# Loading, converting and turning the adjacency between the steps of the first layer's preparation

## The chip, the cores and the metric

The kernel runs on one core of one Trainium2 chip. Times are device microseconds (us) of one execution. The engines are named as in the profile: PE (TensorE; PEld is its weight load), DVE (VectorE), ACT (ScalarE), POOL (GpSimd) and SP (SyncE), whose queue starts the DMA transfers. Each engine runs its own list of instructions in order and waits for the others on semaphores.

## The reference, cut to what matters

Four layers over a graph of N = 4096 nodes with 512 features; `adj` is a 4096 x 4096 int32 matrix of zeros and ones. The first layer is an attention with 8 heads of 64:

```python
Wh = jnp.einsum('ni,hio->hno', x, W)
f1 = jnp.einsum('hno,ho->hn', Wh, a1)
f2 = jnp.einsum('hno,ho->hn', Wh, a2)
e = jax.nn.leaky_relu(f1[:, :, None] + f2[:, None, :], ALPHA)
e = jnp.where(adj[None] > 0, e, NEG)
attn = jax.nn.softmax(e, axis=-1)
h = jnp.einsum('hnm,hmo->hno', attn, Wh)
...
x = _layernorm(x + _L0_gnn_ref(x, adj, L0_gnn_W, L0_gnn_a1, L0_gnn_a2), axis=-1)
```

Two more attention layers and a last layer follow, all with the same `adj`.

## The kernel before

The program is a row of stages, each a block with its own semaphores: `load_adjacency` (L63), then for the three attention layers `prepare` (L213) and `attend`, then the last layer. Between two stages all engines meet at a barrier, the semaphores of the old stage are freed, and POOL sets each semaphore of the new one to one (`start_at_one`).

**load_adjacency** brings the 64 MiB of `adj` once into SBUF as `mask`, a tile of 128 x 16 x 4096 int16 that holds the transposed matrix, one byte for each edge: 0 or -1. The low and the high byte of a word belong to two neighbouring chunks of 128 nodes. It runs 32 times, in two buffers: SP loads 128 rows (2 MiB) into `raw` (L96), DVE compares them with zero and makes bf16 zeros and minus ones in `one` (L104, 4096 columns), PE turns them in 32 blocks of 128 x 128 (L129) into four PSUM banks, and one bank is written to the bytes of `mask` by DVE (L108), three by ACT (L116). The next load of a buffer waits for the conversion that reads it.

**prepare** of layer 0 (number 0, `ln` false) goes over the 4096 rows of x in NG = 8 steps of G = 4 chunks of 128. Ahead of the steps it loads `w_sb` and the attention vectors (L350, L354), DVE makes `wa` of them (L380, L383), and the rows of step 0 are turned and scored. In a step g, each engine has its own order:

- SP: load the x rows of step g + 3 (L310), store the values of the four chunks (L332), each when POOL has made its low half, and in the middle the f1 row of step g + 1 (L327).
- PE: `turn` the x rows of step g + 1 (L610), `products` 0 and 1 (L633, four float32 contractions of 128 x 512 a chunk, into `pW`, one of four PSUM banks), `scores` of step g + 1 (L618), products 2 and 3, `columns` of step g + 1 (L626).
- DVE: `factors` (six small instructions, L427 to L435), `values` of chunks 0 and 1 (L443 and twice L447, which reads `pW`), `f1_rows` of step g + 1 (L419), values of chunks 2 and 3.
- ACT: copies of the turned rows (L527), the exponential `rho` (L546), and for each chunk `high` (L552), the float16 high half of the values.
- POOL: for each chunk the low half, `vh<-vf,vh` (L593), a subtraction over 128 x 1040.

Behind the steps stands a chain of small instructions from `kmax` (L481) to `rowf` (L586) that needs all chunks. Then comes `attend`, whose first transfers are `f1b` (L723) and `val` (L727), which read what the preparation stored.

How the products wait for their bank:

```python
def products(r, b, c):
    pe.wait_ge(v_ready[c], ONE + 3 * (2 * r + b))
    for kc in range(KC):
        last = nc.tensor.matmul(pW[c][:, :], xT[:, b, c, kc, :], w_sb[:, kc, :],
                                start=kc == 0, stop=kc == KC - 1)
    last.then_inc(wx_done, 1)
```

## Time and profile before

| | |
|---|---|
| median of 3 runs | 4701.59 us (4701.49 to 4703.75) |
| the profiled execution | 4706.49 us |
| its span, first to last instruction | 4704.2 us |
| busy in the span | PE 85%, DVE 82%, PEld 76%, ACT 69%, POOL 5% |
| HBM | read 242.35 MB, written 118.42 MB, 77 GB/s over the span |
| the two stages that the change touches | 4.1 to 420.8 us of the span |

The profiled execution took 4.9 us more than the median. The span is cut into 40 slices of 118 us on the page. In the first two the DMA engines are busy 8 and 7 tenths and move 336 and 271 GB/s while PE is at 4 tenths; in the third and the fourth DMA falls to 3 and 2 tenths and PE rises to 9. Busy time of an engine is the time in which it runs instructions. "Idle before" is time in which it stood still ahead of such an instruction, with what ended it.

### The profile page before, as it was taken

What the parts mean: (1) busy time and instruction counts of PE and PEld (TensorE: products, weight loads), DVE (VectorE), ACT (ScalarE), POOL (GpSimd) and SP (SyncE); (2) the same over time, 40 slices, a digit from 0 to 9 for tenths busy, and PEclk for the clock granted to TensorE, in tenths of its full rate; (3) what the DMA queues carried; (4) which work ended last, traced back from release to release, by engine and by line L of the source; (5) the groups of instructions that cost most, each with busy time, mean ns of one, the idle gap of its engine ahead of it and who ended that gap; (6) DMA issues with size and microseconds to landing.
All of it is one profiled execution on the core that took longest, in us unless ns stands there. A gap on an engine that the chain in (4) does not pass through costs nothing. (4 is left out here: it accounts for less than half of the span.)

```text
span 4704.2 us, 202397 instructions
## 1 busy us (share of the span) xinstructions
PE 3996.1 (85%) x86306; PEld 3575.9 (76%) x86306; DVE 3875.3 (82%) x6033; ACT 3248.5 (69%) x2323; POOL 225.5 (5%) x104
## 2 busy tenths in 40 slices
PE   4497999999999687999999999768799999999580
PEld 4345999998989644989989899733799999999350
DVE  5535999999999896999999999897677777777657
ACT  5435999999999544999999999643556555555422
POOL 0032000000000032000000000024000000000000
PEclk7698999999999898999999999989899999999785
DMA  8732101111011163011110111154101010100525
GB/s 336 271 139 93 41 27 36 40 36 40 27 36 31 58 230 131 27 36 36 36 45 27 36 36 36 27 193 162 55 18 49 18 49 18 54 13 9 203 105 214
DMA packets 260148, 361.40 MB, mean 77 GB/s; under 512 B 79200, under 2 KB 177504, under 8 KB 251904
## 3 DMA queue, kind: packets, MB, share of 16 engines
q1 hardware_dynamic: 255872, 352.42, 22.0%
q10 hardware_dynamic: 4224, 8.39, 0.5%
q8 instruction: 21, 0.34, 0.0%
q14 instruction: 31, 0.25, 0.0%
HBM read 242.35 MB, written 118.42 MB: 77 GB/s over the span
## 5 line engine op out<-in xcount | busy, mean ns | idle before, releaser
L779 ACT ACTIVATE y<-f1b,f 128x2048 int8<-128x2048 f32 (+1 forms) x1536 | 2492.2, 1707 | 104.0 <-DVE w L841 72.2
L930 PE MATMUL acc<-val,S 128*128 x40960 | 1844.9, 202 | 54.0 <-issue 14.0
L930 PE MATMUL acc<-val,T 128*128 x40960 | 1783.1, 200 | 1.3 <-ACT T L786 1.3
L930 PEld LDWEIGHTS acc<-val,S 128*128 128x128 bf16 x40960 | 1655.5, 99 | 106.2 <-issue 90.6
L930 PEld LDWEIGHTS acc<-val,T 128*128 128x128 bf16 x40960 | 1625.0, 99 | 1.9 <-issue 1.6
L819 DVE TENSOR_TENSOR y<-y,mask 128x1024 int32<-128x1024 int32 (+1 forms) x768 | 799.0, 1040 | 37.1 <-ACT y L779 37.0
L786 ACT ACTIVATE T<-w,ndelta 128x2048 bf16<-128x2048 int8 (+1 forms) x192 | 328.4, 1710 | 542.8 <-PE acc L930 362.0
L826 DVE TENSOR_SCALAR S<-y,beta 128x2048 bf16<-128x2048 int16 (+1 forms) x768 | 507.6, 661 | 186.0 <-PE acc L930 185.7
L830 DVE TENSOR_SCALAR T<-y,beta 128x2048 bf16<-128x2048 int16 (+1 forms) x768 | 508.0, 661 | 126.3 <-PE acc L930 125.7
L826 DVE TENSOR_SCALAR S<-w,beta 128x2048 bf16<-128x2048 int16 (+1 forms) x768 | 505.8, 659 | 0.3 <-PE acc L930 0.2
L841 DVE TENSOR_SCALAR w<-y 128x1024 int32<-128x1024 int32 (+1 forms) x768 | 456.9, 595 | 0.0
L830 DVE TENSOR_SCALAR T<-w,beta 128x2048 bf16<-128x2048 int16 (+1 forms) x576 | 380.4, 660 | 6.8
L593 POOL TENSOR_TENSOR vh<-vf,vh 128x1040 f16<-128x1040 f32 (+1 forms) x96 | 224.4, 2346 | 3064.7 <-ACT vh L552 3064.5
L633 PE MATMUL pW<-w_sb,xT 128*128 128x512 f32 x768 | 352.8, 614 | 0.0
L633 PEld LDWEIGHTS pW<-w_sb,xT 128*128 128x128 f32 x768 | 148.5, 198 | 188.3 <-issue 188.3
L552 ACT ACTIVATE vh<-vf 128x1040 f16<-128x1040 f32 (+1 forms) x96 | 104.2, 1085 | 218.7 <-DVE vf L447 215.7
L447 DVE TENSOR_TENSOR vf<-pW,rho 128x512 f32<-128x512 f32 x192 | 123.1, 682 | 88.7 <-PE pW L633 88.5
L940 PE MATMUL acc<-ident_bf 128*128 128x2 bf16 x384 | 18.7, 166 | 199.9 <-DVE part L863 138.4
L610 PE MATMUL pT<-ident,x 128*128 128x128 f32 x384 | 66.8, 331 | 142.5 <-DVE x L189 84.8
L129 PE MATMUL adj_turned<-ident_bf,adj_one 128*128 128x128 bf16 x1024 | 101.7, 289 | 100.9 <-DVE adj_one L104 100.9
L129 PEld LDWEIGHTS adj_turned<-ident_bf,adj_one 128*128 128x128 bf16 x1024 | 94.4, 136 | 107.9 <-issue 71.1
L940 PEld LDWEIGHTS acc<-ident_bf 128*128 128x128 bf16 x384 | 14.1, 99 | 207.1 <-issue 144.6
(144 smaller groups left out, 1791.2 us busy)
## 6 DMA issues: line engine op xcount, KB each, us to landing
adj_raw<-in_adj SPq DMA_DIRECT2D x32, 2048.0 KB, 9.8
values<-vh SPq DMA_DIRECT2D x64, 520.0 KB, 2.7
val<-values SPq DMA_DIRECT2D x64, 520.0 KB, 3.9
f1b<-f_rows SPq DMA_DIRECT2D x32, 1024.0 KB, 5.3
attended<-part SPq DMA_DIRECT2D x48, 512.0 KB, 3.3
values<-vh SPq DMA_DIRECT2D x32, 516.0 KB, 2.7
val<-values SPq DMA_DIRECT2D x16, 1032.0 KB, 5.4
x<-in_x SPq DMA_DIRECT2D x16, 1024.0 KB, 6.0
```

Source lines behind the costliest of these rows:

```text
L129: last = nc.tensor.transpose(turned[b][g][:, c, :], one[b][:, j:j + P], ident_bf[:, :])
L447: nc.vector.tensor_tensor(vf[s][:, :, k, 0:D], pW[c][:, :].rearrange("p (h o) -> p h o", h=H), rho[:, c, k, :].rearrange("p (h o) -> p h o ...
L552: nc.scalar.activation(vh[s][:, :, :, 0, :], vf[s][:, :, :, :], ACT.Copy).then_inc(high_ready[s], 1)
L593: nc.gpsimd.tensor_tensor(vh[s][:, :, :, 1, :], vf[s][:, :, :, :], vh[s][:, :, :, 0, :], ALU.subtract)\
L633: last = nc.tensor.matmul(pW[c][:, :], xT[:, b, c, kc, :], w_sb[:, kc, :], start=kc == 0, stop=kc == KC - 1)
L779: nc.scalar.activation(sign_byte[k][:, 1 - byte, :], f1b[s][:, 0, :], ACT.Sign, bias=f12[:, U * jq + 2 * k + byte, bass.ds(H + h, 1)]).the ...
L786: nc.scalar.activation(T[1][:, :], low_byte[(PAIRS - 1) % 2], ACT.Relu, scale=ndelta[:, U * jq + u, bass.ds(h, 1)])\
L819: nc.vector.tensor_tensor(z, z, mask32[:, PAIRS * jq + k, bass.ds(ib * (IB // 2), IB // 2)], ALU.bitwise_and)\
L826: nc.vector.tensor_scalar(S[b][:, :], words, 256.0, beta[:, U * jq + u, 0, bass.ds(h, 1)], ALU.is_ge, ALU.mult).then_inc(s_ready[b], 1)
L830: nc.vector.tensor_scalar(T[b][:, :], words, 0.0, beta[:, U * jq + u, 1, bass.ds(h, 1)], ALU.is_lt, ALU.mult).then_inc(t_ready[b], 1)
L841: nc.vector.tensor_scalar(w[k % 2][:, :].bitcast(I32), y[k][:, :].bitcast(I32), 8, -16711936, ALU.logical_shift_left, ALU.bitwise_and).the ...
L930: last = nc.tensor.matmul(acc[:, c // CPB, at:at + D1], M[u % 2][:, c * P:(c + 1) * P], val[:, U * jq + u, v0:v0 + D1], start=False, stop= ...
```

## The change

`load_adjacency` goes, and a new `load_and_prepare` takes the place of it and of `prepare` for layer 0. `prepare` stays for layers 1 and 2.

The adjacency comes in 64 units of half a row block: 128 rows x 2048 columns, 1 MiB, in three buffers `raw`. A unit holds 8 pairs of neighbouring chunks. DVE's `adj_place(t)` makes of unit t `even` (the even chunks, -256 where there is an edge) and `odd` (the odd chunks, 255 where there is one), 1024 columns each, and ahead of that adds the `odd` of unit t - 1 to its `even`. The sum is 0, -256, 255 or -1, which as int16 has the bytes that `mask` wants. PE's `adj_turn(t)` turns the sum of unit t - 1 in 8 blocks into one PSUM bank, and ACT's `adj_keep(t)` copies that bank as int16 into `mask`. So there are 512 turned blocks in place of 1024, DVE runs three instructions of 1024 columns for a unit (192 in all) in place of one of 4096 and one of 1024 for a row block (64 in all), and ACT copies 64 banks in place of 96.

Eight units (`BEFORE`) stand ahead of the steps, and seven (`SLOTS`) are spread over each of the 8 steps, at the same seven places on SP, DVE, PE and ACT. The steps are written out and not looped. x has one buffer instead of two and is loaded two steps ahead; `pW` has two banks instead of four; `wa_tmp` lies in the second `vf`, so `wa` is made in eight instructions of 1024 columns in place of four of 2048. POOL's work, the chain behind the steps, and everything from `attend` on are unchanged.

```diff
-def load_adjacency(nc, adj, mask, ident_bf):
...
+def load_and_prepare(nc, lay, number, x_in, w, a_src, a_dst, v_dram, f1_dram, cols, ident, adj, mask, ident_bf):
...
+    NG = NC // G
+    QH = NC // 4
+    UNITS = 2 * NC
+    SLOTS = 7
+    BEFORE = UNITS - SLOTS * NG
+    RAWS = 3
...
+        x = sb("x", [P, G, F], F32)
...
+        pW = [ps(f"pW{c}", [P, F], F32) for c in range(2)]
...
+        raw = [sb(f"adj_raw{b}", [P, QH, 2, P], I32) for b in range(RAWS)]
+        even = [sb(f"adj_even{b}", [P, QH, P], BF16) for b in range(2)]
+        odd = sb("adj_odd", [P, QH, P], BF16)
+        words = [ps(f"adj_words{b}", [P, QH, P], BF16) for b in range(2)]
...
+        def edges_at(t):
+            r, h = t // 2, t % 2
+            return adj[r * P:(r + 1) * P, h * (N // 2):(h + 1) * (N // 2)]
+
+        def words_at(t):
+            r, h = t // 2, t % 2
+            return mask[:, h * QH:(h + 1) * QH, r * P:(r + 1) * P]
+
+        def slot(g, k):
+            return BEFORE + SLOTS * g + k
...
+            def load(g):
+                if g > 0:
+                    sp.wait_ge(turned, ONE + G * g)
+                sp.dma_start(x[:, :, :], x_v[g]).then_inc(x_loaded, 16)
+
+            def adj_load(t):
+                sp.dma_start(raw[t % RAWS][:, :, :, :].rearrange("p q k j -> p (q k j)"), edges_at(t)).then_inc(adj_loaded[t % RAWS], 16)
+
+            def adj_reload(t):
+                if t + RAWS < UNITS:
+                    sp.wait_ge(adj_split[t % RAWS], ONE + 2 * (t // RAWS) + 2)
+                    adj_load(t + RAWS)
...
+            def store_values(g, c):
+                sp.wait_ge(low_ready[c % 2], ONE + 2 * g + c // 2 + 1)
+                sp.dma_start(v_v[G * g + c], vh[c % 2][:, :, :, :, :].rearrange("p h k s d -> p (h k s d)"))\
+                    .then_inc(v_stored[c % 2], 16)
+
+            def step(g):
+                adj_reload(slot(g, 0))
+                if g + 2 < NG:
+                    load(g + 2)
+                adj_reload(slot(g, 1))
+                store_values(g, 0)
+                adj_reload(slot(g, 2))
+                store_values(g, 1)
+                adj_reload(slot(g, 3))
+                if g + 1 < NG:
+                    store_f1(g + 1)
+                adj_reload(slot(g, 4))
+                store_values(g, 2)
+                adj_reload(slot(g, 5))
+                store_values(g, 3)
+                adj_reload(slot(g, 6))
...
+            for kc in range(KC):
+                sp.dma_start(w_sb[:, kc, :].rearrange("p (h o) -> p h o", h=H), w[kc]).then_inc(w_loaded, 16)
+            for k, a in enumerate((a_src, a_dst)):
+                sp.dma_start(a_bc[:, k, :], a.partition_broadcast(P)).then_inc(a_loaded, 16)
+            load(0)
+            for t in range(RAWS):
+                adj_load(t)
+            for t in range(BEFORE // 2):
+                adj_reload(t)
+            load(1)
+            for t in range(BEFORE // 2, BEFORE):
+                adj_reload(t)
+            store_f1(0)
+            for g in range(NG):
+                step(g)
+            sp.wait_ge(f1_stored, ONE + 16 * NG)
+            for b in range(2):
+                sp.wait_ge(v_stored[b], ONE + 16 * (NC // 2))
+
...
+            for kc in range(KC):
+                if kc:
+                    dve.wait_ge(wa_step, ONE + 3 * kc)
+                nc.vector.tensor_tensor(wa_tmp, w_sb[:, kc:kc + 1, :].to_broadcast([P, 2, F]), a_bc, ALU.mult)\
+                    .then_inc(wa_step, 1)
+                dve.wait_ge(wa_step, ONE + 3 * kc + 1)
+                nc.vector.tensor_reduce(wa[:, kc, :].rearrange("p (k h) -> p k h", k=2),
+                                        wa_tmp.rearrange("p k (h o) -> p k h o", h=H), AX.X, ALU.add)\
+                    .then_inc(wa_step, 2)
...
+            def adj_place(t):
+
+                if t > 0:
+                    u = t - 1
+                    dve.wait_ge(adj_split[u % RAWS], ONE + 2 * (u // RAWS) + 2)
+                    nc.vector.tensor_tensor(even[u % 2][:, :, :], even[u % 2][:, :, :], odd[:, :, :], ALU.add)\
+                        .then_inc(adj_joined, 1)
+                if t < UNITS:
+                    b = t % RAWS
+                    dve.wait_ge(adj_loaded[b], ONE + 16 * (t // RAWS) + 16)
+                    if t >= 2:
+                        dve.wait_ge(adj_turned[t % 2], ONE + t // 2)
+                    nc.vector.tensor_scalar(even[t % 2][:, :, :], raw[b][:, :, 0, :], 0.0, -256.0, ALU.is_gt, ALU.mult)\
+                        .then_inc(adj_split[b], 1)
+                    if t > 0:
+                        dve.wait_ge(adj_joined, ONE + t)
+                    nc.vector.tensor_scalar(odd[:, :, :], raw[b][:, :, 1, :], 0.0, 255.0, ALU.is_gt, ALU.mult)\
+                        .then_inc(adj_split[b], 1)
...
+                nc.vector.tensor_copy(vf[s][:, :, :, D:D + 1],
+                                      rho[:, c, :, :].rearrange("p k (h o) -> p h k o", o=1)).then_inc(v_ready[c], 1)
+                dve.wait_ge(wx_done, ONE + G * g + c + 1)
+                for k in range(2):
+                    nc.vector.tensor_tensor(vf[s][:, :, k, 0:D], pW[c % 2][:, :].rearrange("p (h o) -> p h o", h=H),
+                                            rho[:, c, k, :].rearrange("p (h o) -> p h o", o=1).to_broadcast([P, H, D]), ALU.mult)\
+                        .then_inc(v_ready[c], 1)
...
+            def step(g):
+                adj_place(slot(g, 0))
+                factors(g)
+                adj_place(slot(g, 1))
+                dve.wait_ge(rho_ready, ONE + g + 1)
+                values(g, 0)
+                adj_place(slot(g, 2))
+                values(g, 1)
+                adj_place(slot(g, 3))
+                if g + 1 < NG:
+                    f1_rows(g + 1)
+                adj_place(slot(g, 4))
+                values(g, 2)
+                adj_place(slot(g, 5))
+                values(g, 3)
+                adj_place(slot(g, 6))
+
+            for t in range(BEFORE):
+                adj_place(t)
+            f1_rows(0)
+            for g in range(NG):
+                step(g)
...
+            def adj_keep(t):
+                if t >= 1:
+                    u = t - 1
+                    act.wait_ge(adj_turned[u % 2], ONE + u // 2 + 1)
+                    nc.scalar.activation(words_at(u), words[u % 2][:, :, :], ACT.Copy).then_inc(adj_kept[u % 2], 1)
...
+            def step(g):
+                if g + 1 < NG:
+                    rows_out(g + 1)
+                adj_keep(slot(g, 0))
+                factors(g)
+                adj_keep(slot(g, 1))
+                high(g, 0)
+                adj_keep(slot(g, 2))
+                high(g, 1)
+                adj_keep(slot(g, 3))
+                if g + 1 < NG:
+                    scores_out(g + 1)
+                adj_keep(slot(g, 4))
+                high(g, 2)
+                adj_keep(slot(g, 5))
+                high(g, 3)
+                if g + 1 < NG:
+                    columns_out(g + 1)
+                adj_keep(slot(g, 6))
+
...
+            def products(g, c):
+                if c >= 2:
+                    pe.wait_ge(v_ready[c - 2], ONE + 3 * (g + 1))
+                else:
+                    pe.wait_ge(v_ready[c + 2], ONE + 3 * g)
+                for kc in range(KC):
+                    last = nc.tensor.matmul(pW[c % 2][:, :], xT[:, g % 2, c, kc, :], w_sb[:, kc, :],
+                                            start=kc == 0, stop=kc == KC - 1)
+                last.then_inc(wx_done, 1)
+
+            def adj_turn(t):
+                if t >= 1:
+                    u = t - 1
+                    pe.wait_ge(adj_joined, ONE + u + 1)
+                    pe.wait_ge(adj_kept[u % 2], ONE + u // 2)
+                    for q in range(QH):
+                        last = nc.tensor.transpose(words[u % 2][:, q, :], even[u % 2][:, q, :], ident_bf[:, :])
+                    last.then_inc(adj_turned[u % 2], 1)
+
+            def step(g):
+                if g + 1 < NG:
+                    turn(g + 1)
+                adj_turn(slot(g, 0))
+                products(g, 0)
+                adj_turn(slot(g, 1))
+                products(g, 1)
+                adj_turn(slot(g, 2))
+                if g + 1 < NG:
+                    scores(g + 1)
+                adj_turn(slot(g, 3))
+                products(g, 2)
+                adj_turn(slot(g, 4))
+                products(g, 3)
+                adj_turn(slot(g, 5))
+                if g + 1 < NG:
+                    columns(g + 1)
+                adj_turn(slot(g, 6))
+
+            turn(0)
+            for t in range(BEFORE // 2):
+                adj_turn(t)
+            pe.wait_ge(wa_step, ONE + 3 * KC)
+            scores(0)
+            columns(0)
+            for t in range(BEFORE // 2, BEFORE):
+                adj_turn(t)
...
-        load_adjacency(nc, adj, mask, ident_bf)
...
-        prepare(nc, eight, 0, x, None, False, w0, *flat, None, v_dram, f1_dram, cols, ident)
+        load_and_prepare(nc, eight, 0, x, w0, *flat, v_dram, f1_dram, cols, ident, adj, mask, ident_bf)
```

On DVE, inside a step of the first preparation. Before, from the end of `factors` over the values of chunks 0 and 1 (the ISA and REGISTER_ALU rows compute and hold waits):

```order
L434 SCALAR_TENSOR_TENSOR rem<-kexp,f 128x4x8
L435 REGISTER_ALU
L435 SCALAR_TENSOR_TENSOR rem<-kexp,f2low 128x4x8
L441 ISA
L443 COPY vf_0<-rho 128x16
L445 REGISTER_ALU
L447 TENSOR_TENSOR vf_0<-pW_0,rho 128x8x64 x2
L443 COPY vf_0<-rho 128x16
L445 REGISTER_ALU
L447 TENSOR_TENSOR vf_0<-pW_0,rho 128x8x64 x2
```

And of after, the same piece on DVE (line numbers are those of the new file):

```order
L360 SCALAR_TENSOR_TENSOR rem<-kexp,f 128x4x8
L361 SCALAR_TENSOR_TENSOR rem<-kexp,f2low 128x4x8
L328 TENSOR_TENSOR adj_even_0<-adj_even_0,adj_odd 128x1024
L335 TENSOR_SCALAR adj_even_0<-adj_raw_0 128x1024
L339 TENSOR_SCALAR adj_odd<-adj_raw_0 128x1024
L369 COPY vf_0<-rho 128x16
L373 TENSOR_TENSOR vf_0<-pW_0,rho 128x8x64 x2
L328 TENSOR_TENSOR adj_even_0<-adj_even_0,adj_odd 128x1024
L335 TENSOR_SCALAR adj_even_0<-adj_raw_0 128x1024
L339 TENSOR_SCALAR adj_odd<-adj_raw_0 128x1024
L369 COPY vf_0<-rho 128x16
L373 TENSOR_TENSOR vf_0<-pW_0,rho 128x8x64 x2
```

Three instructions on the adjacency now stand ahead of each chunk's values, and three behind.

On PE, a step of the preparation before:

```order
L631 ISA
L633 MATMUL pW_0<-w_sb,xT 128x512 x8
L615 REGISTER_ALU
L616 REGISTER_ALU
L618 MATMUL pR<-xT,wa 16x512 x4
L633 MATMUL pW_0<-w_sb,xT 128x512 x8
L623 REGISTER_ALU
L626 MATMUL pC<-ident,frows 128x16 x4
```

And a step on PE after:

```order
L525 MATMUL pT_0<-ident,x 128x128 x16
L559 MATMUL adj_words_0<-ident_bf,adj_even_0 128x128 x8
L549 MATMUL pW_0<-w_sb,xT 128x512 x4
L559 MATMUL adj_words_0<-ident_bf,adj_even_0 128x128 x8
L549 MATMUL pW_0<-w_sb,xT 128x512 x4
L559 MATMUL adj_words_0<-ident_bf,adj_even_0 128x128 x8
L532 MATMUL pR<-xT,wa 16x512 x4
L559 MATMUL adj_words_0<-ident_bf,adj_even_0 128x128 x8
```

Eight turned blocks of the adjacency now stand between any two parts of the step, and each eight wait for a join of DVE.

On SP, the transfers of a step after (before, a step had one load of x, four stores of values and one of f1, and none of the adjacency):

```order
L255 DMA adj_raw_0<-in_adj 128x2048 x2
L252 DMA x<-in_x 128x4x512
L255 DMA adj_raw_0<-in_adj 128x2048
L268 DMA values<-vh_0 128x2080
L255 DMA adj_raw_0<-in_adj 128x2048
L268 DMA values<-vh_0 128x2080
L255 DMA adj_raw_0<-in_adj 128x2048
L264 DMA f_rows<-f1out 8x512
L255 DMA adj_raw_0<-in_adj 128x2048
L268 DMA values<-vh_0 128x2080
```

Seven loads of the adjacency now share SP's queue with the step's stores, and stand behind their waits.

## Rows read from the trace of the kernel before

**Rows 1.** Busy time by stretch; columns: stretch, length, engines, PEclk, DMA share, GB/s

```profile
4.00:208.00 204.00, 101.66 (x1024) 94.43 (x1024) 112.58 (x64) 111.69 (x112) 0.00 (x0) 0.71 0.86 329
208.00:228.00 20.00, 0.04 (x1) 0.04 (x1) 9.21 (x5) 0.00 (x0) 0.00 (x0) 0.50 0.71 184
228.00:402.00 174.00, 165.55 (x503) 75.83 (x504) 65.30 (x146) 58.06 (x86) 60.44 (x29) 0.97 0.34 123
402.00:422.00 20.00, 5.39 (x14) 2.25 (x12) 8.90 (x19) 3.50 (x5) 6.31 (x4) 0.68 0.31 113
```

**Rows 2.** Groups by line, 4 to 422 us: busy us, mean ns, idle before

```profile
L633 PE MATMUL pW<-w_sb,xT 128*128 128x512 f32 x256 | 115.2, 604 | 0.0
L129 PE MATMUL adj_turned<-ident_bf,adj_one 128*128 128x128 bf16 x1024 | 101.7, 289 | 100.9 <-DVE adj_one L104 100.9
...
L116 ACT ACTIVATE mask<-adj_turned 128x1024 bf16 x96 | 91.2, 1028 | 18.1 <-PE adj_turned L129 17.9
L104 DVE TENSOR_SCALAR adj_one<-adj_raw 128x4096 bf16<-128x4096 int32 x32 | 73.4, 2294 | 48.4 <-DMA adj_raw<-in_adj 48.1
L593 POOL TENSOR_TENSOR vh<-vf,vh 128x1040 f16<-128x1040 f32 x32 | 66.7, 2086 | 342.5 <-ACT vh L552 342.4
```

**Rows 3.** Timeline of PE in the preparation: start, length, line, count

```profile
239.99 7.03 PE L633 MATMUL pW<-w_sb,xT 128*128 128x512 f32 x16
...
261.76 0.59 PE L633 MATMUL pW<-w_sb,xT 128*128 128x512 f32 x1
```

**Rows 4.** Groups by shape, DVE, the whole span: busy us, mean ns, idle before

```profile
L841 DVE TENSOR_SCALAR w<-y 128x1024 int32<-128x1024 int32 x512 | 349.9, 683 | 0.0
...
L880 DVE TENSOR_TENSOR part<-part,rden 128x1024 f32<-128x1024 f32 x48 | 58.6, 1220 | 0.1
...
L958 DVE TENSOR_TENSOR mask<-own,loops 128x256 int16<-128x256 int16 x16 | 3.3, 285 | 0.0
```

**Rows 5.** Timeline, one meeting of POOL and DVE in the first preparation

```profile
260.22 2.09 POOL L593 TENSOR_TENSOR vh<-vf,vh 128x1040 f16<-128x1040 f32 x1 [1.34 <-ACT vh L552]
260.42 1.92 DVE L427 TENSOR_SCALAR shifted<-f 128x32 f32 x1 [1.46 <-ACT f L540]
...
262.26 0.17 DVE L428 TENSOR_SCALAR shifted<-f 128x32 f32 x1
```

**Rows 6.** Timeline, POOL and DVE meeting in the preparation of layer 1

```profile
1684.22 6.31 POOL L593 TENSOR_TENSOR vh<-vf,vh 128x1040 f16<-128x1040 f32 x2 [5.04 <-ACT vh L552]
1684.23 2.28 DVE L398 TENSOR_TENSOR x<-o,x 128x2048 f32<-128x2048 f32 x1
...
1686.43 2.08 DVE L427 TENSOR_SCALAR shifted<-f 128x32 f32 x1
```

**Rows 7.** Timeline of PE in the adjacency stage, two row blocks

```profile
104.90 3.59 PE L129 MATMUL adj_turned<-ident_bf,adj_one 128*128 128x128 bf16 x32 [2.09 <-DVE adj_one L104]
...
117.49 1.96 PE L129 MATMUL adj_turned<-ident_bf,adj_one 128*128 128x128 bf16 x32 [2.68 <-DVE adj_one L104]
```

**Rows 8.** Timeline, the starts of the two stages

```profile
4.11 0.97 SPq L96 DMA_DIRECT2D adj_raw<-in_adj  x2
...
201.06 2.86 ACT L116 ACTIVATE mask<-adj_turned 128x1024 bf16 x3 [0.20 <-PE adj_turned L129]
208.07 3.04 SPq L350 DMA_DIRECT2D w_sb<-in_L_gnn_W  x4
...
218.64 2.29 DVE L380 TENSOR_TENSOR wa_tmp<-w_sb,vf 128x2048 f32<-128x2048 f32 x1 [10.44 <-DMA vf<-in_L_gnn_a]
```

**Rows 9.** Timeline, from the last values to the first transfer of the attention

```profile
406.44 1.29 DVE L447 TENSOR_TENSOR vf<-pW,rho 128x512 f32<-128x512 f32 x2 [0.93 <-PE pW L633]
...
420.76 0.35 SPq L723 DMA_DIRECT2D f1b<-f_rows  x1
```

**Rows 10.** Busy time of one stretch in the preparation of layer 1, columns as rows 1

```profile
1680.00:1700.00 20.00, 18.77 (x61) 8.36 (x61) 19.61 (x38) 10.21 (x15) 8.96 (x4) 1.00 0.66 239
```

**Rows 11.** DMA issues, 4 to 422 us: size of each, median us to landing

```profile
x<-in_x SPq DMA_DIRECT2D x8, 1024.0 KB, 6.3
```

264 lines of the change are left out of this document (205 added, 59 removed).

## The prediction

> **What bounds the kernel now.** I read the table of 40 slices first. DMA is high and PE low in the first two slices, and the other way round in the next two. So I cut the start of the span into stretches [rows 1]. From 4 to 208 us, the adjacency, the DMA engines are busy 86% of the time at 329 GB/s, DVE works 113 of 204 us, ACT 112, PE 102. From 228 to 402 us, the steps of the first preparation, PE works 165.6 of 174 us, at a granted clock of 0.97, DVE only 65, ACT 58, and DMA is busy 34%. Between them lie 20 us in which nothing but the weights is loaded and `wa` is made. Two stages with different limits thus stand one behind the other: first the transfers, then PE.
>
> The groups confirm it [rows 2]. DVE's conversions L104 stood idle for 48 us waiting for a load, and PE's turned blocks L129 waited 101 us for those conversions. The products L633 waited for nothing. The attention starts with its first transfer at 420.8 us [rows 9]. All that the change can move lies ahead of it, and what follows is the same program. So I compute when that transfer starts after the change.
>
> **The start.** The first stage gets 43 semaphores in place of 10. Before, 10 of them let the first transfer go at 4.1 us, and freeing 10 and setting up 36 took from 203.9 (the end of ACT's last copies) to 208.1, 4.2 us [rows 8]. The merged stage's first transfer therefore lies between 4.1 and 8.3 us; I take 7. The weights and vectors land 10.6 us behind it, as from 208.07 to 218.64 [rows 8]: 17.6. Making `wa` took DVE 9.2 us [rows 1], and eight halves cost about the same: 27. DVE touches no adjacency until then. Three units have arrived meanwhile, and the load flow stands still. This stretch is a price of the order chosen, since the old stage began converting at once.
>
> **The eight units ahead.** The reload behind unit 0 goes out at about 28.5 and lands 6.3 us later, as the x loads of the same 1 MiB do [rows 11]: 34.8. Four more units and one x load follow at 1.05 MB by 329 GB/s, 3.2 us each: 50.8. With the last unit's instructions the steps begin at 53 us.
>
> **A step, by each resource.** Seven units, four chunks.
>
> - Transfers: 7 x 1.049 MB of adjacency, 1.049 MB of x, 4 x 0.532 MB of values, together 10.5 MB. At the rate of the adjacency stage, 329 GB/s, that is 32 us; if the engines never rested, 329/0.86 = 382 GB/s, it is 27.5 [rows 1].
> - PE: a step takes 21.8 us, from 239.99 to 261.76 [rows 3]. The 56 turned blocks cost 61 ns each at full clock (1.96 us for 32) and 112 ns at half clock (3.59 us) [rows 7]: 3.4 or 6.3 us. Sum 25.2 us at 2.4 GHz.
> - ACT: seven copies at 1.03 us [rows 2] and 58/8 = 7.3 us of the old work [rows 1]: 14.5. ACT hides it.
> - DVE: each unit costs two comparisons of 1024 int32 and one bf16 sum of 1024. The comparisons are between 0.57 (a quarter of L104's 2.29 [rows 2]) and 0.68 us (L841 [rows 4]). The trace has no such sum. A float32 one of this size takes 1.22 us, an int16 one of 256 columns 0.285 [rows 4]. The smaller type points to about 0.69, the nearer row in kind, and 1.22 is the other end. I take 2.07 us for a unit, bounds 1.8 and 2.6: 14.5 for seven. The old work of a step is four times 1.29 [rows 9] and small parts, some 7.5 us. Sum 22.
>
> **What DVE and POOL cost each other.** In the first preparation L427, of 0.17 us by nature as its twin L428 shows, took 1.92 because POOL's subtraction had begun 0.20 us earlier; both ended together [rows 5]. In the second preparation a DVE sum of two SBUF tiles took its normal 2.28 us and POOL's two subtractions, 2.09 each [rows 2], took 6.31 instead, and then L427 took 2.08 [rows 6]. So either one holds the other up for a whole instruction. Before, this fell mostly on idle DVE time. In a merged step a place with three large DVE instructions stands right behind each chunk's values, when ACT needs 1.1 us for the high half and POOL 2.1 behind it. Each of the four subtractions then stops DVE once, by up to 2.09 us: up to 8.4, taken as 7. DVE needs 29 us a step, bounds 22 and 34.
> The Trainium skill, "SBUF — State Buffer", section "SBUF: two separate sides", speaks against this change: DVE and GpSimd share a port pair as an exclusive lock held for the whole instruction, which a DVE instruction takes if it runs in a two-port mode or has two SBUF inputs. The trace agrees. By the rule all three instructions of a unit take part, and the step is the one just summed; had the rows been chance, DVE's share would be 22 us, the transfers alone would set 32, and the whole would come out some 8 us lower.
>
> **The new waits.** PE turns a unit only when DVE has joined it, and the products, scores and columns of the step are queued behind. Walked through by the durations above, PE is ready for each part before DVE asks for it. The tightest place is the step's edge: last join, rows of x turned, products 0, about 8 us on PE against 7 to 9 on DVE. With two banks `pW`, products 2 wait for values 0, which DVE has finished two places earlier: nothing. On SP a reload behind a store waits for POOL's low half, about 3.3 us behind the values, while the unit whose buffer it wants is split 2 to 4 us behind them: up to 1 us later, and a unit is wanted again three places on, 13 us against 6.3 to land [rows 11]: hidden. If DVE paused less, this cover would go first.
>
> **The sum.** Transfers 32, DVE 29, PE 25 lie close, and every step all three wait for each other in a fixed order. The largest is 32, and I add 1 us for waits that don't fall together: 33 us a step, 264 for eight. The tail from the last values to the attention's first transfer was 420.76 - 407.73 = 13.0 [rows 9]. The last place, about 4 us with its stop, lies inside it, so 9 follow the steps. Together 53 + 264 + 9 = 326 us against 420.8: 95 us less. The profiled execution took 4706.5, which gives 4611.7; it stood 4.9 above the median, so 4607 for the median. Formula: 62 us + 8 steps, and each microsecond of a step is 8 in the result.
>
> **Rival 1: the units pack better.** DVE's 29 us set the step and the transfers run near 382 GB/s, for three buffers are always in flight where two were. Steps of 29 to 31.4: 4575 to 4594. For it: DMA share fell to 86% only where a load waited for a conversion. Against: stores and loads share one queue with waits in it.
>
> **Rival 2: DVE is dearer.** The sum of bf16 at 1.22 us, comparisons that read every other 128 columns slower than contiguous ones, and a full stop at each subtraction: 34 and above; with PE's banks coming late, 35 to 40 us: 4623 to 4663. For it: none of the three instructions has its own row. Against: rows 4 price the types close to it.
>
> **Rival 3, slower than before: PE at half clock.** PE would be busy 25 of 33 us, with holes ahead of each group of turned blocks. In the adjacency stage PE was busy 50% in bursts between holes of 2 to 3 us and was granted 0.71 of its clock; in the packed preparation 0.97 [rows 1, 7]. At 1.2 GHz throughout a step is 2 x 21.8 + 6.3 = 50 us: 62 + 400 = 462 us, 41 more than now, 4743. The turning point is a step of 44.9 us. Against it: at half clock PE has no holes left and would be dense again, and in the second preparation PE busy 94% kept 1.00 [rows 10]. A part of each step at 1.2 GHz is likely and fits in 33.
> The Trainium skill, "TensorE: Matmul & The Clock Gate", section "HAM oscillation — how this bites in real kernels", describes this: a kernel that waits for data between groups drops to half rate and starts every group cold. By that the whole would be the 4743 above.
>
> **Rival 4: the overlap doesn't happen.** A wait that chains load, split, turn and store in every place would give steps of 40 to 45: 4663 to 4703.
>
> **How the numbers follow.** The forecast, steps of 31.4 to 35 us (4594 to 4623): 0.50. Rival 1: 0.17. Rival 2: 0.21. Rival 4: 0.07, of which 0.02 within 0.2%. Rival 3: 0.05. The range leaves out the upper end of rival 2, rivals 3 and 4, and what lies below steps of 29.7: 4580 to 4650. A difference under 0.2% (9.4 us) can't be told from none. Faster 0.93, same 0.02, slower 0.05.
>
> **What the profile of after would show.** The first transfer of the attention at about 326 us; the first comparison of the adjacency at 27; step starts some 33 us apart; in the steps DMA busy about 83%, DVE about 85% with comparisons or sums of 2 us where they meet POOL, PE 76% or more at a clock near 0.9; ACT's copies near 1 us. Wrong would be: sums at 1.2 us, comparisons waiting for loads in most places, a clock near 0.5 in the steps, products waited for by DVE, or any change behind the attention's start.

## The result and the profile after

| | before | after |
|---|---|---|
| median of 4 runs each | 4702.67 us (4701.49 to 4706.73) | 4568.74 us (4567.74 to 4572.79) |
| ratio | | 0.9714, 95% interval 0.9699 to 0.9728 |
| the profiled execution | 4706.49 us | 4567.74 us |
| its span | 4704.2 us | 4565.9 us |
| first transfer of the attention | 420.76 us [rows 9] | 286.77 us |

The change makes the kernel 133.9 us faster. The forecast was 4607 us, the range 4580 to 4650: the time lies 38 us below the one and 11 us below the other. The prediction was right on the direction, and wrong on the size and on what holds a step.

Busy time by stretch in the profile of after; columns as in [rows 1]. The stretches are the start, the units ahead of the steps, one step, seven steps, and the last step:

```profile
6.00:28.00 22.00, 3.77 (x16) 3.00 (x16) 9.70 (x9) 3.67 (x5) 0.00 (x0) 1.00 0.84 263
28.00:49.00 21.00, 13.35 (x76) 7.19 (x77) 14.41 (x24) 7.36 (x9) 0.00 (x0) 0.95 0.89 341
133.00:161.00 28.00, 25.47 (x123) 13.85 (x122) 25.50 (x41) 14.45 (x19) 9.68 (x5) 0.93 0.99 382
49.00:245.00 196.00, 177.29 (x838) 95.22 (x836) 173.57 (x282) 101.03 (x126) 65.60 (x27) 0.94 0.97 370
245.00:273.00 28.00, 20.60 (x83) 10.07 (x80) 25.05 (x38) 10.60 (x12) 9.93 (x4) 0.82 0.78 291
```

Where [rows 1] had DMA at 86% beside a half idle PE, and then PE at 95% beside an idle DMA, the 196 us of the steps have both: PE busy 90%, DVE 89%, DMA 97% at 370 GB/s.

The landmarks, in the timeline of after (start, length, engine, line): the first weights, the first comparison, the first sum inside the steps, `products` 0 of two steps in a row, the first instruction behind the steps, the first transfer of the attention:

```profile
6.36 3.67 SPq L289 DMA_DIRECT2D w_sb<-in_L_gnn_W  x4
...
28.05 0.68 DVE L335 TENSOR_SCALAR adj_even<-adj_raw 128x1024 bf16<-128x1024 int32 x1
...
49.82 0.67 DVE L328 TENSOR_TENSOR adj_even<-adj_even,adj_odd 128x1024 bf16<-128x1024 bf16 x1
...
136.40 3.65 PE L549 MATMUL pW<-w_sb,xT 128*128 128x512 f32 x8
...
277.16 1.00 DVE L404 TENSOR_REDUCE kmax<-kexp 128x16 f32<-128x512 f32 x1
...
286.77 0.34 SPq L1109 DMA_DIRECT2D f1b<-f_rows  x1
```

The same products of the next step begin at 164.28, so this full step takes 27.9 us. The six full steps from 48 us on take between 27.5 and 29.0 us, 28.1 in the mean; from 49.82 to 277.16 there are eight steps in 227.3 us, 28.4 each. The tail is 9.6.

The groups of after, 0 to 290 us (busy us, mean ns, idle before), beside [rows 2, 4]:

```profile
L511 POOL TENSOR_TENSOR vh<-vf,vh 128x1040 f16<-128x1040 f32 x32 | 78.0, 2438 | 196.8 <-ACT vh L469 196.8
L439 ACT ACTIVATE mask<-adj_words 128x1024 int16<-128x1024 bf16 x64 | 65.4, 1024 | 90.7 <-PE adj_words L559 90.1
L328 DVE TENSOR_TENSOR adj_even<-adj_even,adj_odd 128x1024 bf16<-128x1024 bf16 x64 | 59.4, 929 | 0.6
L335 DVE TENSOR_SCALAR adj_even<-adj_raw 128x1024 bf16<-128x1024 int32 x64 | 48.5, 758 | 12.8 <-DMA adj_raw<-in_adj 9.5 <-PE adj_words L559 3.2
L339 DVE TENSOR_SCALAR adj_odd<-adj_raw 128x1024 bf16<-128x1024 int32 x64 | 47.3, 739 | 0.0
...
L369 DVE COPY vf<-rho 128x16 f32<-128x16 f32 x32 | 26.3, 821 | 0.0
```

The comparisons waited 48 us for loads before and 9.5 now; PE's turned blocks, 101 us behind DVE before, 39 now. The means of DVE hide two kinds of instruction. The timeline shows them, at two of POOL's subtractions:

```profile
132.62 2.49 POOL L511 TENSOR_TENSOR vh<-vf,vh 128x1040 f16<-128x1040 f32 x1 [2.48 <-ACT vh L469]
133.19 2.47 DVE L328 TENSOR_TENSOR adj_even<-adj_even,adj_odd 128x1024 bf16<-128x1024 bf16 x1
135.58 0.68 DVE L335 TENSOR_SCALAR adj_even<-adj_raw 128x1024 bf16<-128x1024 int32 x1
136.19 0.68 DVE L339 TENSOR_SCALAR adj_odd<-adj_raw 128x1024 bf16<-128x1024 int32 x1
...
155.52 2.52 POOL L511 TENSOR_TENSOR vh<-vf,vh 128x1040 f16<-128x1040 f32 x1 [4.62 <-ACT vh L469]
156.01 2.06 DVE L369 COPY vf<-rho 128x16 f32<-128x16 f32 x1
```

A sum takes 0.67 to 0.69 us alone and 2.47 where POOL had begun 0.57 us earlier; a copy of 16 columns takes 0.17 alone and 2.06 at POOL's side. It is the picture of [rows 5, 6]. Such a lengthening of a DVE instruction beside POOL is called a stop below.

What DVE waited for in the seven steps, 49 to 245 us (line, releaser, us in total, times, longest), and the two large loads there (size, median us to landing):

```profile
DVE f1out L346 <- ACT frows L453: 10.1, 7, 1.9
DVE adj_even L335 <- DMA adj_raw<-in_adj: 6.4, 7, 1.3
DVE vf L373 <- PE pW L549: 4.9, 5, 1.7
```

```profile
adj_raw<-in_adj SPq DMA_DIRECT2D x49, 1024.0 KB, 7.9
...
x<-in_x SPq DMA_DIRECT2D x6, 1024.0 KB, 11.0
```

DVE is idle 22.4 of 196 us, 3.2 a step, and loads are the smaller part of what it waits for.

PE has one large wait a step, at the step's edge, where it needs DVE's join. Its waits in the same seven steps; the edge of one step in the timeline; and the four us behind that edge as a stretch (columns as in [rows 1]):

```profile
PE adj_words L559 <- DVE adj_even L328: 17.3, 9, 2.7
```

```profile
156.32 1.06 PE L539 MATMUL pC<-ident,frows 16*128 16x16 f32 x8
...
159.18 0.67 DVE L328 TENSOR_TENSOR adj_even<-adj_even,adj_odd 128x1024 bf16<-128x1024 bf16 x1
...
159.91 1.03 PE L559 MATMUL adj_words<-ident_bf,adj_even 128*128 128x128 bf16 x8 [2.53 <-DVE adj_even L328]
```

```profile
160.00:164.00 4.00, 3.96 (x28) 3.42 (x28) 3.96 (x4) 3.25 (x6) 2.49 (x1) 0.65 0.85 300
```

From 132 to 160 us PE works 25.4 us and stands for 2.5. DVE runs without a gap from 151.10 us to the join at 159.18, and the stopped copy at 156.01 lies on that way. What DVE did ahead of it, the f1 row, had waited for ACT's copy of PE's scores. So the step is a ring through PE, ACT and DVE, and no engine is busy all of it. Behind the hole PE's granted clock falls: eight turned blocks take 1.03 us instead of 0.61, and 4.37 us pass from them to `products` 0.

So the profile of after by itself names three candidates for what holds the step: DVE with what POOL costs it, the transfers at 97%, PE at 90%. The experiments tell them apart.

### The profile page after: what moved, and what is told of

Its sections match the earlier page's. It is cut to its first block and busy times, and to the rows that moved or that the text cites. A ratio compares the mean times of both kernels' runs of the same rounds, so it can differ in the third digit from the quotient of the medians.

```text
span 4565.9 us, 200816 instructions
## 1 busy us (share of the span) xinstructions
PE 3933.8 (86%) x85794; PEld 3517.1 (77%) x85794; DVE 3914.8 (86%) x6165; ACT 3201.8 (70%) x2276; POOL 238.2 (5%) x104
## 5 line engine op out<-in xcount | busy, mean ns | idle before, releaser
L979 POOL TENSOR_TENSOR vh<-vf,vh 128x1040 f16<-128x1040 f32 (+1 forms) x64 | 159.1, 2502 | 2712.7 <-ACT vh L938 2712.6
L1019 PE MATMUL pW<-w_sb,xT 128*128 128x512 f32 x512 | 232.1, 608 | 0.0
L1019 PEld LDWEIGHTS pW<-w_sb,xT 128*128 128x128 f32 x512 | 97.9, 196 | 123.5 <-issue 123.5
L938 ACT ACTIVATE vh<-vf 128x1040 f16<-128x1040 f32 (+1 forms) x64 | 69.2, 1082 | 118.9 <-DVE vf L833 115.8
L996 PE MATMUL pT<-ident,x 128*128 128x128 f32 x256 | 44.3, 329 | 112.5 <-DVE x L117 84.2
L1249 DVE TENSOR_TENSOR part<-acc,rowf 128x1040 f32<-128x1040 f32 (+1 forms) x96 | 114.1, 1229 | 21.5 <-PE acc L1316 21.5
L439 ACT ACTIVATE mask<-adj_words 128x1024 int16<-128x1024 bf16 x64 | 65.4, 1024 | 90.7 <-PE adj_words L559 90.1
L996 PEld LDWEIGHTS pT<-ident,x 128*128 128x128 f32 x256 | 34.7, 168 | 117.6 <-issue 116.2
```

What stands on the lines that cost most here:

```text
L938: nc.scalar.activation(vh[s][:, :, :, 0, :], vf[s][:, :, :, :], ACT.Copy).then_inc(high_ready[s], 1)
L979: nc.gpsimd.tensor_tensor(vh[s][:, :, :, 1, :], vf[s][:, :, :, :], vh[s][:, :, :, 0, :], ALU.subtract)\
L996: last = nc.tensor.transpose(pT[c % 2][:, kc, :], x[:, b, c, kc * P:(kc + 1) * P], ident[:, :])
L1249: nc.vector.tensor_tensor(part[:, k, :, :, :], acc[:, :, 0:CPB * 2 * D1].rearrange("p n (q k d) -> p k n q d", q=CPB, k=2)[:, k], rowf[:, ...
```

## The experiments

Two theories stood: **DVE** (with its stops at POOL's subtraction) sets the 28 us of a step, or the **transfers** do. Each number below is compared with the changed kernel, 4568.7 us, unless another is named. "First transfer" is that of the attention (286.77 in after), "step" the distance of the same products in two steps (27.9).

### One suspect taken away at a time

**POOL's subtraction cut to 8 columns.** The low halves are zeroed once ahead of the steps and not made.

```diff
-                    nc.gpsimd.tensor_tensor(vh[s][:, :, :, 1, :], vf[s][:, :, :, :], vh[s][:, :, :, 0, :], ALU.subtract)\
+                    nc.gpsimd.tensor_tensor(vh[s][:, 0, 0, 1, 0:8], vf[s][:, 0, 0, 0:8], vh[s][:, 0, 0, 0, 0:8], ALU.subtract)\
```

> The change with POOL's low half of the values cut to 8 columns of 1040 (the rest stays zero, so the low halves are left out), which takes away nearly all of the stops that DVE and POOL cause each other (46 us in the merged stage: the extra over 0.69 us in the sums, comparisons and copies). After had 4568.7 us and steps 28.2 us apart. Theory A, the transfers set the step (DMA busy 97 to 99% there): steps stay at 27.5 to 28.2, 4563 to 4569 us. Theory B, DVE with its stops at POOL sets it (24.9 us busy and 3 us of short waits in 28): DVE falls to about 20 us a step, PE becomes the bound at 25.3, steps 25.5, about 4547 us. Theory C, both at once: as A.

Measured: 4544.39 us (4538.58 to 4547.22), ratio to before 0.9659 [0.9643, 0.9676]; step 25.2. Its stretch of the steps (columns as before), a group and DVE's waits in it, and the first transfer:

```profile
49.00:245.00 196.00, 183.33 (x900) 94.42 (x899) 153.60 (x317) 107.78 (x133) 18.63 (x31) 0.99 1.01 409
```

```profile
L330 DVE TENSOR_TENSOR adj_even<-adj_even,adj_odd 128x1024 bf16<-128x1024 bf16 x55 | 37.4, 680 | 0.3
```

```profile
DVE adj_even L337 <- DMA adj_raw<-in_adj: 23.6, 33, 2.4
DVE f1out L348 <- ACT frows L455: 16.7, 7, 3.0
```

```profile
258.97 0.34 SPq L1111 DMA_DIRECT2D f1b<-f_rows  x1
```

The same edge of a step here:

```profile
173.53 0.62 PE L561 MATMUL adj_words<-ident_bf,adj_even 128*128 128x128 bf16 x8 [0.65 <-DVE adj_even L330]
```

The sum's mean falls from 929 to 680 ns: no stops are left. The same full loads now run at 409 GB/s through the same queue. At 97% and 370 GB/s the DMA engines were not at their limit, and the step was held by the stops that POOL causes. Of the 2.7 us that a step gets shorter, 1.9 are PE's shorter wait at the edge (0.65 in place of 2.53) and 0.7 the work just behind it (3.65 us from these blocks to `products` 0 in place of 4.37), where the granted clock now stays at 1.00.

**The loads halved.** Units behind the first three load half of their columns; the other half of the buffer keeps old edges, so half of the adjacency is left out.

```diff
             def adj_load(t):
+                if t >= RAWS:
+                    sp.dma_start(raw[t % RAWS][:, 0:QH // 2, :, :].rearrange("p q k j -> p (q k j)"), edges_at(t)[:, 0:QH // 2 * 2 * P]).then_inc(adj_loaded[t % RAWS], 16)
+                    return
```

> The change with each adjacency load behind the first three cut to half its columns (512 KiB in place of 1 MiB; the other half of the buffer keeps old edges, so half of the adjacency is left out). All instructions of the engines stay. A step moves 6.9 MB in place of 10.5. Theory A (the transfers alone set the step): steps fall to PE's 25.3 or to what DVE allows, 25.5 to 26.5, and 3 us go ahead of the steps: about 4545 to 4553 us. Theory B (DVE with its stops): only the 6 us of load waits and the start move, 4560 to 4566. Theory C (both at once): steps 27 to 28, 4558 to 4566.

**Both.**

> Both edits together: POOL's subtraction cut to 8 columns, and the adjacency loads halved (low halves and half of the adjacency left out). Theories A and B: no more than the better of the two gives. Theory C (transfers and DVE's stops both stand at 28 us a step): only this kernel moves by more, to PE's 25.3 us a step, 4543 to 4548 us.

Measured: halved loads 4563.78 us (4561.26 to 4566.21), ratio 0.9697 [0.9680, 0.9713], step 27.4; both 4539.56 us (4537.49 to 4543.92), ratio 0.9649 [0.9631, 0.9666], step 25.2. The steps of the first and of the second, and two waits of DVE in the second:

```profile
49.00:245.00 196.00, 178.63 (x843) 96.80 (x843) 174.43 (x289) 101.88 (x127) 69.43 (x28) 0.93 0.76 241
```

```profile
49.00:245.00 196.00, 185.00 (x904) 96.14 (x903) 149.66 (x311) 106.60 (x135) 17.94 (x30) 0.98 0.80 260
```

```profile
DVE vf L378 <- PE pW L554: 23.9, 24, 2.4
DVE f1out L351 <- ACT frows L458: 20.8, 7, 3.0
```

With 241 in place of 370 GB/s the step gets 0.5 us shorter: the transfers cost nearly nothing. In this run DVE waits for no load in the steps, so loads that stand late in SP's queue, behind stores that need POOL's result, can't be what POOL costs the step either. With both, the step is the same 25.2 us as without POOL alone, PE is busy 94% at a clock of 0.98, and DVE waits for PE's products. That is the third limit, PE at its 25.2; some 1.3 us of it PE waits at the edge, 0.55 for the join and 0.72 for ACT's copy of turned rows. The median is 4.8 us below that of POOL's subtraction cut alone, but the attention starts no earlier (260.0 against 258.97), so no step gained it.

**POOL's subtraction run twice.** The opposite test: the second run, on the same data, waits for the first.

```diff
                     nc.gpsimd.tensor_tensor(vh[s][:, :, :, 1, :], vf[s][:, :, :, :], vh[s][:, :, :, 0, :], ALU.subtract)\
+                        .then_inc(low_once[s], 1)
+                    pool.wait_ge(low_once[s], ONE + t + 1)
+                    nc.gpsimd.tensor_tensor(vh[s][:, :, :, 1, :], vf[s][:, :, :, :], vh[s][:, :, :, 0, :], ALU.subtract)\
                         .then_inc(low_ready[s], 1)
```

> The change with POOL's subtraction run twice for each chunk, the same result written again; all else as it is. Theory B (the stops between DVE and POOL set the step): each step gets four more stops of up to 2 us on DVE, and steps grow from 28.2 to 33 to 36 us: 4605 to 4630 us. If the stops are mostly hidden behind transfers or PE: 4570 to 4580, only the tail being 2 us later.

Measured: 4613.9 us (4611.77 to 4614.08), ratio 0.9803 [0.9787, 0.9819], step 33.7. Its steps (49 to 217 us) and two groups:

```profile
49.00:217.00 168.00, 132.66 (x609) 71.53 (x608) 162.17 (x202) 74.19 (x92) 98.59 (x40) 0.90 0.86 314
```

```profile
L340 DVE TENSOR_SCALAR adj_odd<-adj_raw 128x1024 bf16<-128x1024 int32 x58 | 66.0, 1138 | 0.0
...
L370 DVE COPY vf<-rho 128x16 f32<-128x16 f32 x28 | 35.1, 1253 | 0.0
```

DVE is busy 97% of the time, and more of its instructions have a stop. 45 us more for 32 subtractions more are 1.4 us each, of the 2.4 that each takes on POOL.

### What the three buffers and the joining bring

**Two buffers `raw` in place of three.**

```diff
-    RAWS = 3
+    RAWS = 2
```

> The change with two raw buffers of 1 MiB in place of three. My prediction carried the rate of the old stage with its two buffers, 329 GB/s, into the merged step; with three the flow had 375 ahead of the steps and 409 in them when DVE was free. If the number of loads in flight sets the rate, two buffers of 1 MiB that take 7 to 8 us to land and are held 2 us or more each give a unit every 5 us: steps near 35 us, 4610 to 4640 us. If loads are hidden with two as well: 4569 to 4575.

Measured: 4612.39 us (4610.77 to 4617.67), ratio 0.9808 [0.9792, 0.9825], steps of about 33 us (31.8 to 34.4), first transfer at 330.46. Its steps and the first of DVE's waits:

```profile
49.00:217.00 168.00, 131.43 (x600) 70.11 (x600) 123.75 (x203) 72.43 (x89) 45.44 (x19) 0.91 0.89 318
```

```profile
DVE adj_even L335 <- DMA adj_raw<-in_adj: 40.4, 19, 4.5
```

This is close to what was forecast for three buffers: 4612 beside 4607, 330 beside 326, a step of 33, a rate of 318 GB/s. The edit changes nothing but the number of buffers, so the third one is worth 44 us.

**All 64 units ahead.** The joined units and the three buffers stay, the overlap goes: `SLOTS = 0`, the seven places of a step are left empty on all engines.

```diff
-    SLOTS = 7
+    SLOTS = 0
```

> All 64 units stand ahead of the steps and none in them: the joined conversion alone, without the overlap. It tells what the joining is worth by itself and how fast the load flow runs with three buffers of 1 MiB. If three buffers lift the flow from 329 to about 382 GB/s: 61 units at 2.75 us behind 28 us, then steps of 21.8: attention's first transfer at about 28 + 168 + 5 + 175 + 12 = 388 us, 4671 us in all. If the flow stays at 329 GB/s, as my prediction priced it: about 415 us, 4698.

Measured: 4672.42 us (4671.31 to 4675.70), ratio 0.9931 [0.9914, 0.9949], first transfer at 391.17. A stretch in which only units run, and DVE's first wait there:

```profile
50.00:190.00 140.00, 56.49 (x415) 39.39 (x416) 97.49 (x149) 50.92 (x51) 0.00 (x0) 0.76 0.99 375
```

```profile
DVE adj_even L337 <- DMA adj_raw<-in_adj: 36.9, 48, 1.8
```

The joining, the third buffer and the single stage with its start bring 32.5 us together, against the 4704.95 us of before in the same runs; the three were not told apart. The overlap brings 103.7 us more. Once the first of them are over, the steps here take 21.8 us, as in [rows 3]: that they are written out and have two banks `pW` costs and brings nothing. With nothing of the steps beside them, the loads run at 375 GB/s where [rows 1] had 329; they are also of half the size.

**Overlap without joining.** One comparison of 2048 columns to 0 or -1, 16 turned blocks in two banks, two copies by ACT to bytes.

```diff
-                    nc.vector.tensor_scalar(even[t % 2][:, :, :], raw[b][:, :, 0, :], 0.0, -256.0, ALU.is_gt, ALU.mult)\
-                        .then_inc(adj_split[b], 1)
...
-                    nc.vector.tensor_scalar(odd[:, :, :], raw[b][:, :, 1, :], 0.0, 255.0, ALU.is_gt, ALU.mult)\
-                        .then_inc(adj_split[b], 1)
+                    nc.vector.tensor_scalar(one[t % 2][:, :, :, :], raw[b][:, :, :, :], 0.0, -1.0, ALU.is_gt, ALU.mult)\
+                        .then_inc(adj_split[b], 2)
...
-                    for q in range(QH):
-                        last = nc.tensor.transpose(words[u % 2][:, q, :], even[u % 2][:, q, :], ident_bf[:, :])
-                    last.then_inc(adj_turned[u % 2], 1)
+                    for k in range(2):
+                        pe.wait_ge(adj_kept[k], ONE + u)
+                        for q in range(QH):
+                            last = nc.tensor.transpose(words[k][:, q, :], one[u % 2][:, q, k, :], ident_bf[:, :])
+                        last.then_inc(adj_turned[k], 1)
```

> The overlap without the joining: each unit is compared in one DVE instruction of 2048 columns into zeros and minus ones, PE turns 16 blocks of it into two banks, and ACT writes both banks to the bytes of the mask. DVE's part of a step falls by 7 x 0.6 us or more, ACT's rises by 7 us, PE's by 56 x 61 ns to 28.7 us. If PE's dense queue is the next bound, steps 28.7 to 29.5 us and 4572 to 4580 us: the joining is worth little once the overlap is there. If DVE with its stops at POOL were all that counts, steps would fall to 25 or 26: about 4550.

Measured: 4581.38 us (4575.66 to 4584.02), ratio 0.9736 [0.9720, 0.9752], step 30.7: above what was expected of it. Its steps and DVE's first two waits:

```profile
49.00:217.00 168.00, 157.47 (x973) 91.08 (x972) 94.54 (x148) 112.24 (x139) 49.17 (x22) 0.96 0.95 351
```

```profile
DVE vf L363 <- PE pW L540: 30.2, 16, 2.4
DVE f1out L336 <- ACT frows L444: 23.3, 5, 5.0
```

DVE has become light, 56%, and it waits for PE, busy 94%. In the overlapped program the joining is worth 12.6 us: it takes work from PE and ACT and gives some to DVE, which in after is as busy as PE (89 and 90%).

### Work moved off the engine that sets the step

**The low half on DVE.** The same subtraction, issued by DVE one place later; POOL has nothing left to do in the steps.

```diff
+            def low(g, c):
+                s = c % 2
+                dve.wait_ge(high_ready[s], ONE + 2 * g + c // 2 + 1)
+                nc.vector.tensor_tensor(vh[s][:, :, :, 1, :], vf[s][:, :, :, :], vh[s][:, :, :, 0, :], ALU.subtract)\
+                    .then_inc(low_ready[s], 1)
```

> The low half of the values is made by DVE in place of POOL, behind the next unit, so nothing is left out and the two engines no longer stop each other. DVE gets four more sums of 1040 columns a step (1.23 us each, 4.6 by start to start) for stops of 5.7 us. Theory B (DVE with stops sets the step): DVE 20 + 4.6 = 24.7, PE 25.3, steps 25.7 to 27, 4550 to 4560 us. If the stops were hidden and only POOL's small version of e1 freed transfers or the start: 4569 or more.

Measured: 4558.20 us (4554.33 to 4560.61), ratio 0.9687 [0.9670, 0.9703], step 27.2. Its steps and the group of the moved subtraction:

```profile
49.00:217.00 168.00, 158.69 (x746) 85.90 (x745) 147.00 (x277) 89.45 (x114) 0.00 (x0) 0.93 1.00 388
```

```profile
L380 DVE TENSOR_TENSOR vh<-vf,vh 128x1040 f16<-128x1040 f32 x32 | 39.4, 1230 | 0.0
```

DVE takes over 4 x 1.23 = 4.9 us a step and still is busy less, 87.5% in place of 88.6%, in a shorter step. It paid more for POOL doing this (5.9 us of stops a step, worked out below) than it pays for doing it itself.

**`even` made by ACT**, as the edge (0 or 1) times -256, and **both moves together**:

```diff
+                    nc.scalar.activation(even[t % 2][:, :, :], raw[b][:, :, 0, :], ACT.Copy, scale=-256.0)\
+                        .then_inc(adj_split[b], 1)
```

> The comparison that makes even goes to ACT, as a copy scaled by -256 (edges taken to be 0 or 1, as they are). DVE loses 7 x 0.6 = 4.2 us a step and keeps the stops at POOL; ACT goes from 14.5 to about 21.7 us. Theory B: DVE about 23.7 us with its waits, PE's 25.3 is next, with the stops still delaying some joins: steps 25.5 to 27, 4548 to 4560 us. Against it, ACT's longer queue could hold up the rows and the high halves: 4565 to 4575.

> Both moves of the last two runs together: the low half on DVE, even on ACT. Nothing is left out (edges taken to be 0 or 1). DVE about 20.5 us a step without stops, ACT about 22, transfers 25.7 us at the 409 GB/s seen with POOL's work cut, PE 25.3. If DVE's time and its stops were what held the step above PE's queue: steps 25.5 to 26.5, 4542 to 4552 us, the fastest complete version. If the waits that remained in those two runs come from the fixed order of the queues: 4553 to 4562.

Measured: `even` on ACT 4563.49 us (4561.72 to 4564.98), ratio 0.9700 [0.9684, 0.9716]; both 4559.63 us (4555.44 to 4563.41), ratio 0.9692 [0.9676, 0.9708]. The first lies between its two expectations. The second misses the one for a step near PE's time and falls into the other, for waits that come from the fixed order of the queues. The first's waits of DVE, and the steps and the first transfer of the second:

```profile
DVE f1out L342 <- ACT frows L456: 14.3, 6, 2.7
DVE adj_even L328 <- ACT adj_even L437: 11.8, 12, 1.7
```

```profile
49.00:217.00 168.00, 154.82 (x773) 80.86 (x772) 128.96 (x240) 132.96 (x163) 0.00 (x0) 0.99 1.01 401
```

```profile
267.17 0.34 SPq L1118 DMA_DIRECT2D f1b<-f_rows  x1
```

DVE gets 4 us a step lighter, but now waits for an ACT that is busy 76 to 79%. In the second the attention starts 8.5 us before that of the low half on DVE (275.70), and its profiled execution is 4.9 us the shorter, since the part of the program that nobody changed (the span less the first transfer) took 4286.4 us in it against 4282.8. The medians, 4559.6 and 4558.2, don't show a gain. Over all kernels here that part took between 4277.8 and 4286.4 us, with no order that these runs explain.

**The changed kernel and the low half on DVE again**, on one chip:

> The changed kernel once more, beside the next one on the same chip. 4564 to 4574 us; steps 28 us apart and the attention's first transfer at 287 us again. The rest of the program behind it took 4278 to 4286 us in the kernels so far without an edit there, so some 4 us of any difference belong to no step.

> The low half on DVE, once more, on the same chip as the changed kernel. If the 11 us between their transfers count in full: 4553 to 4563 us, 0.2% under the changed kernel. If they were chip or chance: within 3 us of it.

Measured: 4568.98 us (4568.20 to 4573.37) and 4558.36 us (4557.41 to 4563.22), ratios 0.9714 [0.9700, 0.9727] and 0.9692 [0.9679, 0.9705]. The low half on DVE is 10.6 us, 0.23%, faster than the changed kernel, in 5 runs each whose ranges don't meet. It computes everything, and of the complete versions tried only both moves together, which the runs can't tell from it, are as fast.

## Why the prediction was right or wrong

The forecast summed to a first transfer of the attention at 326 us; it came at 286.8. Of the 39.2 us, 36.7 lie in the steps (264 against 227.3), 3.2 in the start (53 against 49.8), and the tail gave 0.6 back (9 against 9.6).

- **The start: right.** First transfer 7, measured 6.4; weights landed 17.6, measured 17.8 (when `wa` begins); first comparison 27, measured 28.05. The eight units took 21.8 us in place of 26: 341 GB/s with three loads in flight.
- **The transfers, 32 us a step: this is the step that failed.** The 329 GB/s of [rows 1] were taken as the rate of the queue. They are the rate of two buffers that each wait for their conversion. In the merged steps the loads gave 318 GB/s with two buffers, 370 with three, and 409 once DVE was quick to free them; with nothing beside them three gave 375. The 10.5 MB that were priced at 32 us thus passed in a step of 27.9, and at 409 GB/s they need 25.7. That halving the loads took only 0.5 us off the step shows that the transfers did not set it at all. The prediction saw that a load waited for a conversion and wrote 27.5 us as the other end, but read "never rested" from a busy share of 86%, and a share of 97% still left room for a tenth more. It forecast a DMA share of 83% and a PE share of 76% in the steps; they were 97% and 90%.
- **The 1 us on top: in the wrong place.** It was added to the transfers. DVE is the term that needed an allowance: busy 24.8 us a step, it stood idle for 3.2 more, for ACT's rows, PE's products and loads. That DVE waits for products was named as a sign of being wrong; it does, 4.9 us in seven steps.
- **DVE, 29 us: right in kind, slightly high.** The sum of bf16 was taken at 0.69 and takes 0.68. A unit was taken at 2.07; its three instructions start 0.60 us apart, 1.81. The stops were taken at 7 us: over their undisturbed lengths the five stopped groups hold 47 us in 32 subtractions, 5.9 a step. With its waits that makes the 28 us measured, by a smaller load and larger waits than written. The stops come once for each subtraction, as said. The lower bound of 22 us was added up with 2.07 for a unit; with its own lower bound of 1.8 and no stops the sum is 20. By the Trainium skill, "SBUF — State Buffer", section "SBUF: two separate sides", a DVE instruction with two SBUF inputs or in a two-port mode and one of GpSimd exclude each other by a lock on a shared pair of ports, held for the whole instruction; this case's rows agree (the sum's 2.47 us beside POOL's 2.49, the copy's 2.06), and so do the runs that take POOL's instruction away (24 us less) and double it (45 us more).
- **PE, 25.2 us: right; its wait was missed.** With POOL cut to 8 columns the step is 25.2 us, and stays there when the loads are halved too. The place called the tightest, the step's edge, is where PE waits: 2.5 us for the join in a step of after. The prediction walked through it and found that PE would be ready in time; it was PE that had to wait.
- **ACT hides its work: right** in after (52% busy in the steps), and no more once it makes `even`.
- **The cover for SP's reload: right.** Landing took 7.9 us in place of the 6.3 of [rows 11], the x loads 11.0, and DVE waited for loads 6.4 us in seven steps.
- **Behind the attention's start: nearly as said.** 4.3 us less in a part that is the same program, 4283.4 before and 4279.1 after; within the scatter named above, and no part of the explanation.

**Rival 1** (DVE sets the step, the transfers run near 382 GB/s) had the right mechanism: 370 to 382 GB/s were measured. Its steps of 29 to 31.4 were still too long, since it kept DVE's unit at 2.07 and the stops at 7. The range ended at steps of 29.7, above what its own term for DVE at its lower bound allowed (22 us) and above the 27.5 of the transfers: the range's low end was drawn by the forecast and not by the bounds of the terms. By them it should have reached 62 + 8 x 27.5 = 282 us, 4563.

**Rival 2** fell with the sum at 0.68 and comparisons of alternating 128 columns at 0.68, the same as contiguous ones. **Rival 3** fell by its size: the mean granted clock in the steps was 0.94, PE busy 90%. But what it described is there once a step. At five of the six edges between 75 and 220 us PE had stood for 1.8 to 2.7 us, and the four us from there were granted 0.50 to 0.69; at 103 us, behind a hole of 1.8, the clock stayed at 1.00. That a part of each step would run at 1.2 GHz was forecast. It costs some 0.7 us a step, by the 4.37 and 3.65 us above. What the Trainium skill describes in "TensorE: Matmul & The Clock Gate", section "HAM oscillation — how this bites in real kernels", a kernel that waits for data between groups and starts every group cold, thus holds here for one group of turned blocks in seven; the others follow PE's other work without a large hole and take 0.61 us for eight. The mean clock was 0.76 where the blocks stood alone (all units ahead), 0.82 in the last step. **Rival 4** fell: nothing in the seven places chains.

## What to carry to other kernels

Read the rate of a queue from a stretch in which nothing made its loads wait; a rate that a buffer's turnaround set is that buffer's, and a third buffer raised it from 318 to 370 GB/s here. When stages are laid over each other, sum each engine's work and what the engines cost each other at a shared port, which was free while one of them stood idle: after the merge an instruction of POOL took as much from DVE as DVE would need to do it itself, or more. Look for the wait that ends last: here PE's, at the step's edge, for a join that the stops on DVE made late. And let the range reach to the smallest sum that the bounds of the terms allow.

## What the runs showed of the hardware beyond that

- The DMA engines' busy share says little about their rate near its top: 97 to 99% at 370 to 382 GB/s, 1.01 at 401 to 409, all with loads of 1 MiB from one queue.
- POOL's subtraction lasts longer at DVE's side: 2438 ns in the mean in after, 2092 with all units ahead and 2086 in [rows 2]. DVE's record of the same operation is 1230 ns.
- DVE's instructions of 1024 columns are recorded at 0.68 us and start 0.60 apart. A sum over recorded lengths comes out 12% too high.
- ACT turns 1024 columns of int32 in SBUF to bf16 in 1.05 us, about what its copy out of PSUM takes (1.02).
